# One-core conv-attention kernel: the hand-ordered steps of all engines and of the DMA queue in another order

## What was changed

No instruction is added or taken away; the five engines' lists and SyncE's are put in another order. SyncE loads the first parameters ahead of the first rows of x, then images 0, 3, 2 and 1, and only then the second parameters and the block-2 weights. At the start `first_means` goes ahead of two of the seven warm-ups, `group_matrices` on VectorE goes behind `first_group`, and several zero fills on ScalarE go ahead of `normed1(0)`. `rstd_rows(0)` stands ahead of `group_means(0, 1)`. Useless matmuls keep their number and change their places. At the end, the channel-attention steps of image 3 on VectorE (`inverse_norms`, `scaled_scores`, `softmax_divide`, `copy_uw`, `copy_wmc`) stand between its `conv2` steps instead of behind them. The middle is reordered throughout in the same manner; it is left out here.

```diff
--- before.py
+++ after.py
@@ -447,6 +447,9 @@
             def load_params1():
                 sp.dma_start(wt[:, 0:N1], params[:, 0:N1]).then_inc(s_w1, 16)
 
+            def load_params2():
+                sp.dma_start(wt[:, N1:N2], params[:, N1:N2]).then_inc(s_w2, 16)
+
             def load_blocks():
                 blocks_of(wq, "wqkT", 2 * C, s_w3)
                 blocks_of(wspi, "w_spi", SPN, s_w3)
@@ -485,19 +488,19 @@
                 for n in range(2):
                     sp.dma_start(ob[P:C, n * HB:(n + 1) * HB], xs[c][rows(n), 2, :]).then_inc(s_out[c], 16)
 
+            load_params1()
             load_x0_rows()
-            load_params1()
             load_x(0)
+            load_x(3)
+            load_x(2)
             load_x(1)
-            sp.dma_start(wt[:, N1:N2], params[:, N1:N2]).then_inc(s_w2, 16)
+            load_params2()
             load_blocks()
-            for i in range(2, B):
-                load_x(i)
             load_biases()
             shift_t(0)
             shift_u(0)
+            store(0)
             shift_t(1)
-            store(0)
             shift_u(1)
             store(1)
             shift_t(2)
@@ -1024,28 +1027,24 @@
             warm_up(2)
             warm_up(3)
             warm_up(4)
+            first_means()
             warm_up(5)
             warm_up(6)
-            first_means()
             keep_warm()
             keep_warm()
             keep_warm()
-            keep_warm()
+            center(0)
             setup_ln()
-            keep_warm()
             group_means(0, 0)
-            center(0)
-            keep_warm()
             pixel_var(0)
             keep_warm()
             keep_warm()
-            keep_warm()
-            group_means(0, 1)
+            setup_qkv()
             keep_warm()
             keep_warm()
-            setup_qkv()
             rstd_rows(0)
             setup_bias()
+            keep_warm()
             keep_warm()
             keep_warm()
             q_product(0)
@@ -1053,32 +1052,36 @@
             keep_warm()
             keep_warm()
             keep_warm()
+            group_means(0, 1)
             v_product(0)
             score_rows(0, 0)
-            fill_values(0)
             keep_warm()
-            fill_values(0)
+            keep_warm()
+            keep_warm()
+            keep_warm()
             score_rows(0, 1)
             score_rows(0, 2)
             center(1)
             score_rows(0, 3)
+            pixel_var(1)
             score_rows(0, 4)
+            score_rows(0, 5)
+            fill_values(0)
+            setup2()
+            score_rows(0, 6)
+            score_rows(0, 7)
+            rstd_rows(1)
+            fill_values(0)
+            setup2_proj()
+            max_rows(0)
+            q_product(1)
+            k_product(1)
+            v_product(1)
+            scores_t(0, 0)
             fill_values(0)
             fill_values(0)
-            score_rows(0, 5)
-            pixel_var(1)
-            score_rows(0, 6)
-            score_rows(0, 7)
-            setup2()
-            rstd_rows(1)
...
@@ -1299,40 +1302,40 @@
             t_weights(2)
             t_product(2)
             conv1_a(3)
+            conv1_b(3)
             ci1_product(2)
-            conv1_b(3)
             conv1_last(3)
             transpose_x(3, 0)
             transpose_x(3, 1)
+            transpose_x(3, 2)
             ci2a(2)
-            transpose_x(3, 2)
             gram_x(3)
             gram_w(3)
             ci2b(2, 0)
             head_scores(3)
+            norms(3)
             ci2b(2, 1)
             ci2b(2, 2)
-            norms(3)
+            sp_out_a(2)
+            k_scaled(3)
             ci2b(2, 3)
             ci2b(2, 4)
-            sp_out_a(2)
-            sp_out_b(2)
             ci2b(2, 5)
-            k_scaled(3)
-            sp_in_a(3)
             t_head(3)
             divided_attn(3)
             t_weights(3)
             attn_weights(3)
+            sp_out_b(2)
             ci2b(2, 6)
-            map_mean(2)
             t_product(3)
+            sp_in_a(3)
             sp_in_b(3)
             ci1_product(3)
+            map_mean(2)
+            ci2a(3)
+            attended_last(2)
             attended_a(2)
-            ci2a(3)
             attended_b(2)
-            attended_last(2)
             attended_last_b(2)
             ci2b(3, 0)
             ci2b(3, 1)
...
@@ -1791,317 +1794,317 @@
                                        ALU.add, ALU.add).then_inc(oo_s.of(c), 1)
 
             setup_zeros()
+            setup_ln()
             first_stats(0)
             first_stats(1)
-            setup_ln()
             first_moments()
+            channel_stats(0, 0, 0)
+            first_group()
             group_matrices()
-            first_group()
-            channel_stats(0, 0, 0)
+            first_shift()
+            normed1_half()
             channel_stats(0, 0, 1)
             channel_stats(0, 0, 2)
-            first_shift()
-            normed1_half()
             moments(0, 0)
-            channel_stats(0, 1, 0)
-            channel_stats(0, 1, 1)
-            group_stats(0, 0)
             setup_qkv()
             pixel_var(0)
+            setup_marks()
+            group_stats(0, 0)
+            setup_weights()
+            channel_stats(0, 1, 0)
+            setup2_a()
+            layer_norm(0)
+            setup_bias()
+            channel_stats(0, 1, 1)
             channel_stats(0, 1, 2)
             moments(0, 1)
-            group_stats(0, 1)
-            setup2_a()
-            setup_weights()
-            layer_norm(0)
-            group_shift(0, 1)
-            setup_marks()
-            setup_bias()
-            setup_slot1()
             q_low(0)
             k_low(0)
+            group_stats(0, 1)
             v_copy(0)
-            setup2_b()
             group_shift(0, 0)
-            channel_stats(0, 2, 0)
+            group_shift(0, 1)
+            setup_slot1()
             row_max(0, 0)
             row_max(0, 1)
             row_max(0, 2)
             row_max(0, 3)
+            pixel_var(1)
             row_max(0, 4)
             row_max(0, 5)
-            pixel_var(1)
+            setup2_b()
+            setup2_c()
             row_max(0, 6)
             row_max(0, 7)
             split_max(0)
-            setup2_c()
             layer_norm(1)
             setup2_d()
+            channel_stats(0, 2, 0)
+            channel_stats(0, 2, 1)
             q_low(1)
             k_low(1)
             v_copy(1)
             row_max(1, 0)
             row_max(1, 1)
-            channel_stats(0, 2, 1)
             row_max(1, 2)
             row_max(1, 3)
             row_max(1, 4)
             row_max(1, 5)
             row_max(1, 6)
             row_max(1, 7)
+            channel_stats(0, 2, 2)
             split_max(1)
-            setup2_e()
...
             conv2(3, 2)
-            sp_conv(2, 6)
-            conv2(3, 3)
-            sp_conv(2, 7)
             gram_copy(3, 0)
             gram_copy(3, 1)
+            conv2(3, 3)
+            gelu_product(2, 0)
             conv2(3, 4)
             conv2(3, 5)
+            times_w(3)
             conv2(3, 6)
-            gelu_product(2, 0)
             gelu_product(2, 1)
-            times_w(3)
+            clamp_norms(3)
             conv2(3, 7)
             conv2(3, 8)
-            clamp_norms(3)
+            inverse_norms(3)
             conv2(3, 9)
+            scaled_scores(3)
             conv2(3, 10)
+            softmax_divide(3)
             conv2(3, 11)
+            copy_uw(3)
             conv2(3, 12)
             conv2(3, 13)
-            inverse_norms(3)
+            copy_wmc(3)
             conv2(3, 14)
             conv2(3, 15)
-            scaled_scores(3)
-            softmax_divide(3)
-            copy_uw(3)
-            copy_wmc(3)
+            pad_t(3)
             ci1_weights(2)
             channel_product(2)
-            pad_t(3)
             ci1_scale(3)
             ci1_weights(3)
             sp_conv(3, 0)
             sp_conv(3, 1)
+            gate_one(2)
             sp_conv(3, 2)
-            gate_one(2)
             sp_conv(3, 3)
             sp_conv(3, 4)
             sp_conv(3, 5)
...
@@ -2367,60 +2370,60 @@
             load_small()
             setup_ln()
             zero_back(0, 0)
+            zero_back(0, 1)
+            zero_front(0)
+            zero_back(0, 2)
+            zero_front(1)
+            zero_front(2)
+            zero_front(3)
+            zero_back(0, 3)
+            zero_front(4)
+            zero_front(5)
+            zero_back(0, 4)
             normed1(0)
+            zero_back(0, 5)
             squares(0)
             rstd_copy(0)
-            zero_front(0)
-            zero_front(1)
-            zero_front(2)
             q_high(0)
...
```

More of the change, by code:

```diff
@@ L1148, in _ @@
             k_product(2)
+            v_product(2)
             k_scaled(0)
             sp_in_a(0)
+            score_rows(2, 0)
+            sp_in_b(0)
             t_head(0)
```

(219 more changed lines are left out.)

295 lines of the change are left out of this document (122 added, 173 removed).

## What the kernel has to compute

```python
x = x + _L0_conv_ref(_gn(x), ...)   # block 1
x = x + _L1_conv_ref(_gn(x), ...)   # block 2

def _L0_conv_ref(x, ...):           # block 1: attention over the 1024 pixels, one head
    x_attn, x_skip = x[:, :48], x[:, 48:]
    xn = layer norm of x_attn over its channels
    q, k, v = batch norm of (w_qkv @ xn)           # 16, 16 and 48 channels
    attn = softmax(q^T k * scale)                  # 1024 x 1024 for each image
    out = v @ attn^T
    return batch norm of (w_proj @ relu(concat(out, x_skip)))

def _L1_conv_ref(x, ...):           # block 2: attention over channels, 8 heads of 24
    q, k, v = qkv_w @ x
    attn = softmax(l2norm(q) @ l2norm(k)^T * temperature)
    at = attn @ v
    conv_x = conv3x3_depthwise(conv1x1(v))         # dw1, dw2
    t = conv1x1(at)                                # 192 to 32 channels
    ci2 = conv1x1(conv7x7_dilated3(conv3x3(t)))    # depthwise ci2a, ci2b, then ci2c
    channel_map = conv1x1(t * ci1(mean(t)) * ci2)
    at = at + channel_map
    sp = conv1x1(conv_x)                           # 192 to 96 channels
    x1, x2 = split(conv3x3_depthwise(sp))
    at = at * sigmoid(conv1x1(gelu(x1) * x2))
    conv_x = conv_x * sigmoid(mean(channel_map))
    return proj_w @ (at + conv_x) + proj_b
```

## Where the time went without the edit

| | before |
|---|---|
| time, median of 3 runs | 343.95 us (343.79 to 353.21) |
| span of the profiled execution | 346.6 us |
| TensorE (PE) busy | 314.0 us, 91% |
| VectorE (DVE) busy | 265.3 us, 77% |
| ScalarE (ACT) busy | 166.6 us, 48% |
| GpSimd (POOL) busy | 23.1 us, 7% |
| chain that ended last | PE 62%, DVE 17%, ACT 13%, issue 3%, DMA 3% |
| mean granted TensorE clock | 0.979 |

### Profiler output for the unedited kernel

One profiled execution on the slowest core, in us unless ns is written; L12 is line 12 of the kernel. 1 busy time (PEld: TensorE's weight loads), 2 busy tenths in 40 slices (PEclk: granted clock), 3 DMA queues, 4 the chain that ended last, 5 costly groups with the idle time before them and its releaser, 6 DMA issues.

```text
span 346.6 us, 6558 instructions
## 1 busy us (share of the span) xinstructions
PE 314.0 (91%) x2736; PEld 151.2 (44%) x2736; DVE 265.3 (77%) x506; ACT 166.6 (48%) x290; POOL 23.1 (7%) x30
## 2 busy tenths in 40 slices
PE   7999997999899999999999899999998779887995
PEld 5555632342447436433543345453343354433431
DVE  6879548745499876897997698869877999769654
ACT  1157055645631496358332587075606781364320
POOL 2320100000003100001000200010000001000000
PEclk9999569999999999999999999999999999999999
DMA  8670000000000013000000430000030130013006
GB/s 213 201 195 8 2 0 0 3 0 2 1 2 0 2 34 73 0 2 0 2 3 0 123 74 2 2 0 2 0 94 0 34 71 2 2 35 71 2 0 182
DMA packets 6090, 12.45 MB, mean 36 GB/s; under 512 B 2094, under 2 KB 2734, under 8 KB 5934
## 3 DMA queue, kind: packets, MB, share of 16 engines
q1 hardware_dynamic: 5548, 11.97, 13.2%
q10 hardware_dynamic: 514, 0.08, 0.2%
HBM read 5.32 MB, written 3.15 MB: 24 GB/s over the span
## 4 chain that ended last, share of the span: by engine, by line
PE 62%; DVE 17%; ACT 13%; issue 3%; DMA 3%; SPq 1%; POOL 0%; ACTq 0%; DVEq 0%; POOLq 0%
PE psB L522 9%; ACT pT L2235 5%; DVE cx L1751 5%; PE psR L522 4%; PE psR L901 4%; PE psO L707 4%; PE psA L522 3%; PE psA L698 3%; PE psO L522 3%; PE psS L522 2%; PE psA L676 2%; DMA up<-up 2%; PE psB L1011 2%; PE psA L901 2%; DVE nmp L1611 2%
## 5 line engine op out<-in xcount | busy, mean ns | idle before, releaser
L1762 DVE SCALAR_TENSOR_TENSOR dd<-spp,wt,dd 112x1024 f32<-112x1024 f32 x32 | 41.1, 1283 | 2.6 <-ACT dd L2348 1.9
L1751 DVE SCALAR_TENSOR_TENSOR cx<-cpA,dw2w,cx 128x1024 f32<-128x1024 f32 x32 | 40.9, 1277 | 0.1
L2235 ACT ACTIVATE pT<-psA 128x1024 f32<-128x1024 f32 x24 | 24.6, 1023 | 19.3 <-PE psA L698 16.8
L707 PE MATMUL psO<-pT,vt 128*64 128x512 f32 x96 | 25.0, 610 | 0.4
L1611 DVE TENSOR_REDUCE nmp<-psA 128x2 f32<-128x1024 f32 x16 | 19.6, 1224 | 7.6 <-PE psA L676 7.4
L1751 DVE SCALAR_TENSOR_TENSOR cx<-cpB,dw2w,cx 128x512 f32<-128x512 f32 x32 | 23.7, 742 | 0.1
L901 PE MATMUL psR<-up,wb 128*32 128x256 f32 (+1 forms) x336 | 21.3, 383 | 0.8 <-DMA up<-up 0.8
L1512 DVE BATCH_NORM_STATS2 st<-x 128x6 f32<-128x512 f32 x24 | 16.0, 686 | 0.2
L698 PE MATMUL psA<-qs,ks 50*128 50x512 f32 x48 | 12.3, 508 | 2.4 <-ACT pT L2235 0.9
L901 PEld LDWEIGHTS psR<-up,wb 128*32 128x32 f32 (+1 forms) x336 | 9.7, 109 | 9.4 <-issue 2.8
L2595 POOL TENSOR_TENSOR gr<-gvar,mhalf 128x2 f32<-128x2 f32 x8 | 5.6, 696 | 117.1 <-DVE gvar L1554 117.1
(11 more groups left out here) (466 smaller groups left out, 699.5 us busy)
## 6 DMA issues: line engine op xcount, KB each, us to landing
up<-up SPq DMA_DIRECT2D x12, 200.0 KB, 3.1
out_dram<-x SPq DMA_DIRECT2D x8, 256.0 KB, 2.2
x<-x_dram SPq DMA_DIRECT2D x3, 512.0 KB, 7.5
wt<-params_dram SPq DMA_DIRECT2D x1, 1151.5 KB, 8.7
tp<-tp SPq DMA_DIRECT2D x8, 136.0 KB, 2.4
x<-x_dram SPq DMA_DIRECT2D x8, 128.0 KB, 5.3
out_dram<-x SPq DMA_DIRECT2D x8, 128.0 KB, 2.4
x<-x_dram SPq DMA_DIRECT2D x1, 320.0 KB, 4.6
```

Source lines behind the costliest of these rows:

```text
L707: last = mm(s.o_ps[rows(n), :], s.vt[:, t, :], s.pT[t % 2][:, n * HB:(n + 1) * HB], start=(t == 0), stop=(t == NKT - 1))
L1751: v.scalar_tensor_tensor(acc, img, dw2w[:, blk, tap:tap + 1], acc, ALU.mult, ALU.add).then_inc(cv_s.of(c), 1)
L1762: v.scalar_tensor_tensor(acc, t.spp[:, dy:dy + HH, dx:dx + WW], par("w_spdw")[:, tap:tap + 1], acc, ALU.mult, ALU.add).then_inc(dv_s.of(c), 1)
L2235: a(s.pT[t % 2][:], s.scoreT_ps[:], ACT.Exp).then_inc(ex_s.of(b), 1)
```

## Measured

The changed kernel takes 333.12 us (330.89 to 334.25) against 343.95 us, 10.83 us less; the two medians stand at 0.9685 to 1. The profiled execution of the changed kernel took 334.25 us, with a span of 332.0 us.

The account below looks back on a forecast made before the run. The prediction took the kernel as bound mostly by TensorE, busy for 314.0 of 346.6 us. It summed 343.95 - 2.5 (start) - 3 (end) = 338.5 us, with a range of 332 to 344.5.

Parts of the forecast that it names:

- the middle: Between start and end, nearly full of TensorE work: counted at zero, give or take 3 us.
- the clock: TensorE's dip from 30 to 50 us, about 6.8 us of full-clock time lost: expected about the same size, counted as nothing.
- The forecast's slower case: Reordered scores and late image leave TensorE more early gaps; low clock lasts twice as long, 6.8 us more; slower: chance 0.05.
- The start: Path to first layer norm: first matmul at about 6.5 us, inverse deviations' wait about 1 us shorter; together 2.5 us off.
- The end: Near the end, image 3's scores on VectorE, interleaved with its last convolution steps: about half of 6.2 us leaves, 3 us.

## Looking back

### Why the prediction was right, and where it missed

The forecast was 338.5 us, between 332 and 344.5. The kernel takes 333.1, so direction and range held, the range by 1.1 us; the gain, 10.8 us, is twice the forecast 5.5. That the sum came so close is in part luck: the middle, counted at nothing, gained more than the 3 us that were left for it, and the clock, counted at nothing, took some 6.6 us back. The forecast's slower case, given as about 345.5 us, adds up to 345.25; nothing rests on that.

The main cause: with the same instructions TensorE waits less, 22.3 us instead of 32.6 in the profiled executions, where the new order puts independent work; 3.9 us of the difference lie in the stage of image 2's attention and 5.3 in the last 70 us. That is 10.3 of the 14.6 us between the two spans. The other 4.3 us are busy time of TensorE (314.0 and 309.7 us, with the ends of matmuls modelled); what they consist of was not worked out. Of executions at the same mean granted clock, the new order is 17.4 us shorter (328.7 at 0.977 against 346.1 at 0.979). With only the part from image 2's attention to the end in the new order the kernel was 10.3 us shorter at one clock; with only image 3's end in it, 5.2; with that end alone put back, the changed kernel lost 6.8.

**The start, forecast at 2.5 us.** The mechanism that was named is there, and in executions whose clock held there its size is about right; in the changed kernel's profiled execution the clock fell, and the gain is not there. In that execution the first matmul came at 6.55 us instead of 8.00, but the first layer norm at 20.45 instead of 20.00. TensorE was busy 1.13 and 1.34 us in the two windows of 2 us from 8 to 12, and the clock stood at half from 14 to 18 us; useless matmuls at that clock stood ahead of the product that was to come earlier. Three other kernels, which share the changed kernel's start step for step and differ only later, ran this stretch without that fall: the layer norm came at 17.16, 17.43 and 17.90 us, and the product 0.3 us behind the inverse deviations instead of 1.5. The kernel before and four others with its start have it at 18.89 to 20.00 us. So the fall does not belong to the order alone. With two useless matmul steps moved into the gap ahead the clock held as well, and the layer norm ran at 17.44 us; since it also held with the gap open, that the steps held it is not shown. The first attention starts 2.8 us earlier (48.72 against 51.56 us); the order also puts image 0's maxima ahead of the query and key products of image 1, which the prediction did not have. Little of such a lead is left at image 1's padded convolution output, 126.50 against 125.70 us here. In a kernel with the new start whose clock held up to the first attention, that began at 41.89 us and the output came at 119.85, with a fall of the clock near 100 us between them; in three with the old start the two came at 45.47 to 46.10 and at 119.99 to 120.85. Why the lead goes is open. Image 1's late load held nothing up: VectorE reads it at 17.31 us, and waits for no load there.

**The clock, counted at nothing.** This step was wrong. The profiled execution of before, at 0.979, was one with a low stretch; ten of 14 others ran at 0.992 to 0.997 with spans of 341.4 to 342.7 us. The changed kernel ran at 0.966 to 0.977 each time, and in all 26 executions of the five kernels with the new start, in one of them with the two steps moved, the mean was 0.978 or less. In the kernel before, the step from 0.994 to 0.979 goes with 341.7 and 346.1 us of span, 4.4 us. So at its median the kernel before stands 4.4 us better than the execution compared at one clock, and the changed kernel 2.2 us worse (333.12 against 330.89): together 6.6 of the 17.4 us, which leaves the 10.8 us between the two medians (343.95 and 333.12). With only the early part in the new order, 3.7 us were saved at one clock and none in the time (ratio 1.0043). Why the new start goes with a lower clock is open.

**The end, forecast at 3 us.** The right chain, and a term sized too small: the new end gains 5.2 us by itself and 6.8 in the new order. With image 3's channel-attention chain alone put back, the changed kernel lost 4.4 us at one clock. The prediction had interleaving alone do it, and that does not hold: with only that chain brought forward the old kernel gained nothing (345.9 us against 346.1 at 0.979), though its exponentials came 3.3 us earlier. TensorE waited 1.33 us for the chain, and behind that wait the clock fell, which by an estimate from the clock's rows took about 3.4 us; without the fall the gain would have been 1.3 us. In the new order three steps of the 7 x 7 convolution fill the wait and the clock stays up there. That these steps are what makes the difference was read from the traces; other steps of the end, moved with them, were not tried one by one.

**The middle, forecast at zero within 3 us.** This step was sized wrong. From image 1's to image 3's padded convolution output the kernel before takes 144.6 us (125.70 to 270.33) and the changed one 135.1 (126.50 to 261.60), 9.5 us less, about half of it up to image 2's; the granted clock is 1.00 in all four windows. TensorE's idle time in the first half fell from 5.20 to 1.35 us. There, image 0's closing products lay between the end of image 2's attention products and its projection, 11.4 us (166.23 to 177.61); now they lie between the attention products, where TensorE waited for exponentials, and 5.6 us are left (167.98 to 173.55). The last of the attention products and the first of the projection, before and after:

```profile
164.34 1.89 PE L707 MATMUL psO<-pT,vt 128*64 128x512 f32 x8
...
177.61 1.94 PE L522 MATMUL psA<-xm,wp 128*64 128x512 f32 x8
```

```profile
166.90 1.08 PE L710 MATMUL psO<-pT,vt 128*64 128x512 f32 x4
...
173.55 1.94 PE L525 MATMUL psA<-xm,wp 128*64 128x512 f32 x8
```

That the middle gains is shown by the runs, 10.3 us for the late part against 5.2 for the end alone; that this move is what gains was read from the traces and not run by itself.

**A rival that is too small: tile shapes.** Counted over the traces' TensorE rows, changes of the array's tile shape fall from 199 to 184. Behind 60 us, a group of matmuls overlaps the one before it by 0.17 us (median) at the same shape and by 0.07 at another, so by an estimate 15 changes are worth about 1.5 us of 17.4. The Trainium skill, TensorEngine Tiling (Array Packing), Key Properties, says that changing the tiling mode drains TensorE. The traces fit that, at 0.10 us of overlap less for each change.

### What to carry to other kernels

A kernel whose engine is 91% busy can still gain several per cent from order alone: look at idle time stage by stage, and put independent steps of another image into each serial chain's waits. Bringing a chain forward may be half of the edit: here the chain alone gained nothing, and the whole new end, which also fills the wait that the chain makes, gained 5.2 us. Before pricing anything, hold the mean granted clock of the profiled execution against those of the other executions, and compare kernels at equal clock; and before a fall of the clock is put down to a wait, look for an execution with the same wait and no fall.

### What the runs showed of the hardware

The granted clock fell to half behind short waits inside stretches in which TensorE was otherwise busy: behind one of 1.33 us near 291 us in the two kernels of the old order that had image 3's chain brought forward, and behind 1.36 us with its neighbours near 12 us in the changed kernel. The lower clock then lasted for some 7 us each time. But such a wait does not settle it: with the same start and 2.2 us of idle time from 4 to 12 us another kernel kept the full clock, and so did the kernel with only the new end, which waited 1.40 of the 4 us from 276 to 280. Nor is such a wait needed: in the kernel before the clock fell near 35 us, with TensorE busy for 11.3 of the 12 us from 24 to 36 and no wait over 0.4 us, and stayed at half up to about 49. What decides is open. Executions of one kernel a few us apart differ in it: 328.7 us at 0.977 and 332.0 at 0.966 in the changed kernel.

The savings of parts do not add: 10.3 us late and 3.7 early make 14.0, and the whole 17.4 at equal clock.
